# First attention: the VectorE program written out over 32 tiles, statistics aggregated in place, the split of the maxima one head step into the next tile

## What was changed

The loop over groups of four tiles on VectorE becomes straight code over all 32 tiles. `mx` gets a second buffer. The split of tile t's maxima is issued after the reduces of head step 0 of tile t+1, without a wait between its two operations and the count-up of `split_ready`. `bn_stats` of a finished tile moves from behind head step 6 to behind head step 3, `bn_aggr` from behind step 7 to behind step 4 and writes `mv` itself, so that the copy is gone; the reciprocal stays behind step 5. On TensorE only the first `turn_m` is issued later, within the lead-in.

```diff
--- before.py
+++ after.py
@@ -376,7 +376,7 @@
         vctx = [st.sb(f"vctx{u}", [P, W]) for u in range(2)]
         pr = [st.sb(f"pr{k}", [P, 2, W]) for k in range(2 * G)]
         raw = [st.sb(f"raw{u}", [P, 2, W]) for u in range(2)]
-        mx = st.sb("mx", [P, 2, G, I])
+        mx = [st.sb(f"mx{u}", [P, 2, G, I]) for u in range(2)]
         mhl = [st.sb(f"mhl{u}", [P, 2, G, 2, I], BF16) for u in range(2)]
         m_t = [st.sb(f"m_t{u}", [G * 2 * I, W], BF16) for u in range(2)]
         num = [st.sb(f"num{u}", [P, W]) for u in range(2)]
@@ -589,8 +589,8 @@
                     for i in range(I):
                         for gp in range(2):
                             pass_a(t, 0, t, i, gp)
-                    if t == 0:
-                        turn_m(0, 0, 1)
+                        if t == 1 and i == 1:
+                            turn_m(0, 0, 1)
 
                 def values_of_head_before(t, i, c):
                     n = I * t + i - 1
@@ -669,50 +669,48 @@
                 vec.sem_inc(a_free, 2)
                 c = Chain(vec, steps)
 
-                def maxima(t, u, between=()):
-                    for i in range(I):
-                        for gp in range(2):
-                            at(vec, a_ready, 16 * t + 2 * i + gp + 1)
-                            nc.vector.tensor_reduce(mx[:, :, 2 * gp:2 * gp + 2, i].rearrange("p c g -> p g c"), ps_a[gp][:], AX.X, ALU.max).then_inc(a_free, 1)
-                        if 0 <= i - I + len(between):
-                            c.join()
-                            between[i - I + len(between)]()
+                def reduce(t, i):
+                    for gp in range(2):
+                        at(vec, a_ready, 16 * t + 2 * i + gp + 1)
+                        nc.vector.tensor_reduce(mx[t % 2][:, :, 2 * gp:2 * gp + 2, i].rearrange("p c g -> p g c"), ps_a[gp][:],
+                                                AX.X, ALU.max).then_inc(a_free, 1)
+
+                def split_maxima(t):
+                    m, part = mx[t % 2], mhl[t % 2]
                     at(vec, m_turned, t + 1)
                     at(vec, a_free, 16 * t + 18)
-                    c.link(nc.vector.tensor_scalar(mhl[u][:, :, :, 0, :], mx[:], -1.0, None, ALU.mult))
-                    c.step(nc.vector.scalar_tensor_tensor(mhl[u][:, :, :, 1, :], mx[:], -1.0, mhl[u][:, :, :, 0, :], ALU.mult, ALU.subtract))
+                    c.link(nc.vector.tensor_scalar(part[:, :, :, 0, :], m[:], -1.0, None, ALU.mult))
+                    nc.vector.scalar_tensor_tensor(part[:, :, :, 1, :], m[:], -1.0, part[:, :, :, 0, :], ALU.mult, ALU.subtract).then_inc(split_ready, 1)
+
+                def invert(t):
+                    at(vec, nd_loaded[t % 2], ND * (t // 2) + ND + 1)
+                    nc.vector.reciprocal(den[t % 2][:], den[t % 2][:]).then_inc(den_inverted, 1)
+
+                def stats(t):
+                    at(vec, res_done, t + 3)
+                    c.step(nc.vector.bn_stats(env.st6[:, t % 4, :], env.x[:, t, :]))
+
+                def aggregate(t):
                     c.join()
-                    vec.sem_inc(split_ready, 1)
-
-                def invert(t, h, u):
-                    at(vec, nd_loaded[u], ND * h + ND + 1)
-                    nc.vector.reciprocal(den[u][:], den[u][:]).then_inc(den_inverted, 1)
-
-                def stats(t):
-
-                    def begin():
-                        at(vec, res_done, t + 3)
-                        c.step(nc.vector.bn_stats(env.st6[:, 0, :], flat(env.x[:, bass.ds(t, 1), :])))
-                    return [begin,
-                            lambda: [c.link(nc.vector.bn_aggr(env.st2[:, 0, :], env.st6[:, 0, :])),
-                                     c.step(nc.vector.tensor_copy(flat(env.mv[:, bass.ds(t, 1), :]), env.st2[:, 0, :]))]]
-
-                for t in range(AHEAD + 2):
-                    maxima(t, t % 2)
-                invert(0, 0, 0)
-                c.close()
-                with vec.Fori(0, LOOP) as r:
-                    for s in range(QUAD):
-                        h = 2 * r + (s + 1) // 2
-                        maxima(QUAD * r + s + 2 * AHEAD, s % 2,
-                               between=[lambda: invert(QUAD * r + s + 1, h, (s + 1) % 2)] + stats(QUAD * r + s))
-                        c.close()
-                for n in range(QUAD * LOOP, NT):
-                    if n + 1 < NT:
-                        invert(n + 1, (n + 1) // 2, (n + 1) % 2)
-                    for step in stats(n):
-                        c.join()
-                        step()
+                    c.step(nc.vector.bn_aggr(env.mv[:, t, :], env.st6[:, t % 4, :]))
+
+                for t in range(NT):
+                    for i in range(I):
+                        reduce(t, i)
+                        if i == 0 and t:
+                            split_maxima(t - 1)
+                        if i == 3 and t >= 2 * AHEAD:
+                            stats(t - 2 * AHEAD)
+                        if i == 4 and t >= 2 * AHEAD:
+                            aggregate(t - 2 * AHEAD)
+                        if i == 5 and t >= AHEAD + 1:
+                            invert(t - AHEAD - 1)
+                split_maxima(NT - 1)
+                for t in range(NT - 2 * AHEAD, NT):
+                    if t + 1 < NT:
+                        invert(t + 1)
+                    stats(t)
+                    aggregate(t)
                 c.close()
 
 
```

## The computation

```python
def _L0_xattn_ref(qkv, y):
    N_HEADS = 16
    bs, width, length = qkv.shape
    ch = width // N_HEADS
    q = qkv.reshape(bs * N_HEADS, ch, length)
    k = v = y.reshape(bs * N_HEADS, ch, -1)
    scale = 1.0 / math.sqrt(math.sqrt(ch))
    weight = jnp.einsum('bct,bcs->bts', q * scale, k * scale)
    weight = jax.nn.softmax(weight.astype(jnp.float32), axis=-1).astype(weight.dtype)
    a = jnp.einsum('bts,bcs->bct', weight, v)
    return a.reshape(bs, -1, length)
...
    x = x + _L0_xattn_ref(_layernorm(x, axis=-1), ctx_2048)
    x = x + _L0_ffn_ref(_layernorm(x, axis=-1), L0_ffn_A, L0_ffn_Bw, L0_ffn_Wg)
```

## Baseline

| | before |
|---|---|
| median of three runs | 3655.35 us |
| profiled execution, its own time | 3658.42 us |
| its span in the trace | 3656.7 us |
| TensorE busy in the span | 2967.7 us (81%) |
| VectorE busy in the span | 2109.2 us (58%) |
| 500 to 600 us: TensorE, VectorE, ScalarE, GpSimd busy | 94.20, 87.49, 71.58, 22.37 us |
| 500 to 600 us: granted TensorE clock | 0.97 |
| 700 to 800 us: TensorE, VectorE, GpSimd busy, clock | 96.71, 88.61, 5.83 us, 1.00 |
| TensorE's halt for the maxima in a tile with GpSimd quiet (at 515.45 us) | 0.40 us |
| VectorE's reduce of two heads' scores (L676) | 1.23 us, 512 of them |

### Profiler output for the unedited kernel

One profiled execution on the slowest core, in us unless ns is written; L12 is line 12 of the kernel. 1 busy time (PEld: TensorE's weight loads), 2 busy tenths in 40 slices (PEclk: granted clock), 3 DMA queues, 4 the chain that ended last, 5 costly groups with the idle time before them and its releaser, 6 DMA issues. The chain is left out here.

```text
span 3656.7 us, 73800 instructions
## 1 busy us (share of the span) xinstructions
PE 2967.7 (81%) x23362; PEld 2172.3 (59%) x23363; DVE 2109.2 (58%) x4949; ACT 1486.2 (41%) x3303; POOL 673.4 (18%) x674
## 2 busy tenths in 40 slices
PE   1899999998788467289967657958639999999999
PEld 0333333333677233266645446748539999999999
DVE  7888888884563488731156531163655555555554
ACT  0667777777222233133323314513333333333332
POOL 3112122200001366330131060165310000000000
PEclk9999999999899799579988578979879999999999
DMA  6123333321601100121122023431130000000000
GB/s 184 33 92 98 96 95 97 91 59 34 184 0 46 27 21 17 58 95 45 61 68 89 1 84 123 129 90 56 36 104 1 6 6 6 6 0 6 6 6 6
DMA packets 220430, 206.69 MB, mean 57 GB/s; under 512 B 44227, under 2 KB 200544, under 8 KB 220278
## 3 DMA queue, kind: packets, MB, share of 16 engines
q1 hardware_dynamic: 211062, 179.57, 16.5%
q0 software_dynamic: 9216, 25.12, 2.0%
HBM read 130.17 MB, written 79.04 MB: 57 GB/s over the span
## 5 line engine op out<-in xcount | busy, mean ns | idle before, releaser
L676 DVE TENSOR_REDUCE l0a_mx<-l0a_ps_a 128x4 f32<-128x1024 f32 x512 | 609.8, 1218 | 103.0 <-PE l0a_ps_a L556 90.7
L643 ACT ACTIVATE l0a_pr<-l0a_ps_e 128x512 f32<-128x512 f32 x1024 | 559.4, 595 | 211.0 <-PE l0a_ps_e L566 203.3
L3326 DVE SCALAR_TENSOR_TENSOR l3f_sg<-l3f_sg,l3f_wt,l3f_ps_u 128x96 f32<-128x96 f32 x1024 | 253.2, 309 | 304.5 <-ACT l3f_sg L918 304.5
L918 ACT ACTIVATE l3f_sg<-l3f_ps_g 128x384 f32<-128x384 f32 x256 | 125.9, 492 | 569.2 <-PE l3f_ps_u L831 568.8
L581 PE MATMUL l0a_ps_o<-l0a_pr,l0a_v 128*20 128x256 f32 x4096 | 329.6, 394 | 5.6 <-issue 5.5
L566 PE MATMUL l0a_ps_e<-l0a_q,l0a_k 128*128 128x256 bf16 x2048 | 321.7, 279 | 2.1 <-ACT l0a_pr L643 1.1
L831 PE MATMUL l3f_ps_g<-l3e_gate,l3f_xt 128*128 128x384 f32 x1536 | 316.7, 341 | 0.0
L831 PE MATMUL l3f_ps_u<-l3e_up,l3f_xt 128*128 128x384 f32 x1536 | 309.6, 336 | 0.0
L831 PE MATMUL l3f_ps_y<-l3e_down,l3f_ht 128*128 128x256 f32 x1536 | 306.0, 295 | 1.6 <-DVEq L983 1.6
L566 PEld LDWEIGHTS l0a_ps_e<-l0a_q,l0a_k 128*128 128x128 bf16 x2048 | 147.2, 98 | 234.2 <-ACT l0a_pr L643 182.2
L831 PEld LDWEIGHTS l3f_ps_u<-l3e_up,l3f_xt 128*128 128x128 f32 x1536 | 271.5, 188 | 0.0
(11 more groups left out here) (535 smaller groups left out, 5338.4 us busy)
## 6 DMA issues: line engine op xcount, KB each, us to landing
l0a_q<-l0a_qs SPq DMA_DIRECT2D x128, 96.0 KB
l0a_k<-l0a_ks SPq DMA_DIRECT2D x128, 96.0 KB
slots_in<-zero SPq DMA_DIRECT2D x1, 10240.0 KB, 32.8
l2e_xi<-slots_in SPq DMA_DIRECT2D x80, 128.0 KB, 2.1
slots_out<-l2e_yo SPq DMA_DIRECT2D x80, 128.0 KB, 1.7
l3w_raw<-l_grouped SPq DMA_DIRECT2D x16, 384.0 KB, 3.9
wbuf<-in_L_ffn_W_dram SPq DMA_DIRECT2D x4, 1408.0 KB, 12.5
l0a_o_rows<-l0a_raw SPq DMA_DIRECT2D x128, 40.0 KB
```

The costliest lines, as they stand in the source:

```text
L643: nc.scalar.activation(pr[(i % 2) * G + g][:], ps_e[g % 2][:], ACT.Exp).then_inc(e_done, 1)
L676: nc.vector.tensor_reduce(mx[:, :, 2 * gp:2 * gp + 2, i].rearrange("p c g -> p g c"), ps_a[gp][:], AX.X, ALU.max).then_inc(a_free, 1)
L918: nc.scalar.activation(sg[g % 2][:], ps_g[g % 2][:, 0:W], ACT.Silu).then_inc(sems.sg_ready, 1)
L3326: c.step(nc.vector.scalar_tensor_tensor(h[:, cols], sg[:, cols], w.wt[u][:, k:k + 1], ps[:, cols], ALU.mult, ALU.mult))
```

## Measured

Run time went down by 0.71%.

The changed kernel takes 3630.14 us, the median of four runs (3629.17 to 3632.53), against 3656.06 us before (now the median of four runs too): ratio 0.9929, 95% interval 0.9912 to 0.9946. That is 26 us less, half of the interval's width being about 6 us. The profiled pair differs by 29.3 us in its spans.

A forecast was written before the change was run, and what follows sets the result against it. TensorE was taken to set the pace in the first attention; 36 us from six groups, about 4 from eight quiet tiles and 1 from loop's end and tail gave 3655 - 41 = 3614 us, range 3600 to 3634.

The forecast's parts named there:

- about three pairs: First attention, TensorE after the longest halt: about three head pairs at 2.49 us instead of 1.42, an estimated 2.8 us.
- per four tiles that is 5.1 + 2.8 = 7.9 us: First attention, TensorE's loss per four tiles before the change: 5.1 us of halts plus 2.8 us of slower pairs.
- I keep a halt of 1.2 us there, and 0.7 in the tile that splits the queries: Halts left after the change: 1.2 us where splits meet GpSimd's 2.12 us operation, 0.7 in the query-splitting tile; 1.9 us together.
- 6.0 us a group: First attention: saving forecast per four tiles, 7.9 us of loss less the 1.9 us left.
- six such groups: First attention: six groups of four tiles, each saving 6.0 us, were to give 36 us.
- The eight tiles with quiet GpSimd give about 4: First attention: the eight tiles in which GpSimd is quiet were to save about 4 us.
- The strongest way to the other side: Moved splits wait out GpSimd's 2.12 us operation in two tiles of four, 10 us per group: 3668 us; slower: 0.03.

## Afterwards

### Why the prediction was right, and which terms of its sum were not

**The main cause.** The changed kernel is 26 us faster (3630.14 against 3656.06 us) because TensorE, which sets the pace, no longer stands still for the row maxima: it had stood there for longer than it must wait at that place for something else. The tiles come in groups of four, named here by what GpSimd does in them: nothing but the residual (quiet), splitting the next keys (key tile), applying the norm to the next queries, and splitting them (query tile). Before, the split of the maxima stood behind the reciprocal, the statistics and the copy without room between, and waits for GpSimd came on top: in the key tile at 530.67 us the copy took 0.98 us instead of 0.17, the second half of the split 1.03 instead of 0.22. TensorE then found both PSUM buffers of scores unreduced and stood still for 0.40 us in the quiet tile and 1.88, 1.52 and 1.29 us in the others. At the same place TensorE waits 0.74 us anyway, for ScalarE to empty the PSUM bank of the values, and that wait runs beside the halt; what the halts had above it cost 2.5 us a group. Behind the 1.88 us halt the granted clock fell to 0.50 (1.2 GHz) for about three pairs of heads, which cost 2.8 us more. After the change there is no halt for the maxima left once the lead-in (the work ahead of the steady tiles) is over, and the granted clock is 1.00 from 100 to 860 us.

The one part that brings most of this by itself is the split's place. With the split one head step later alone (and gone with it the wait for its end before its count-up), in the old loop and with the copy and the late statistics kept, the kernel took 3632.03 us, 24 us less. But it isn't the only way there: with everything but that move the kernel took 3636.44 us, 20 us less, and the intervals of the two ratios (0.9917 to 0.9950 and 0.9920 to 0.9953) overlap. The parts remove the same halts, so no share of the 26 us belongs to one of them.

**The direction and the mechanism held.** The prediction said that small VectorE operations pile up behind the reciprocal and that spreading them removes the halts; so it was. By the starts of the reciprocals, one group of four tiles fell from 102.39 us (506.39 to 608.78) to 97.18 us (486.91 to 584.09). The prediction put the reduced clock at 2.8 us a group, as "about three pairs" of 2.49 us; three whole ones would be 3 x (2.49 - 1.42) = 3.2. The trace before has two of 2.50 us and one of 2.08, 7.07 us for three (541.21 to 548.28), which is 2.8 us over 3 x 1.42. The key tile gives 28.22 - 24.33 = 3.9 us, of which 1.88 - 0.74 = 1.14 is halt and the other 2.8 is clock. TensorE's starts of the third and fourth pair behind the halt:

```profile
546.20 0.61 PE L556 MATMUL l0a_ps_a<-l0a_k,l0a_q 24*128 24x256 bf16 x4
...
548.28 0.39 PE L556 MATMUL l0a_ps_a<-l0a_k,l0a_q 24*128 24x256 bf16 x4
```

**The step that failed: "per four tiles that is 5.1 + 2.8 = 7.9 us".** The prediction took each halt at its full length, 5.1 us in a group. But beside each halt TensorE would have waited 0.74 us anyway, until ScalarE had emptied the values' PSUM bank. Only what a halt has above that counts: 1.14 in the key tile, 0.78 and 0.55 in the two query tiles and nothing in the quiet one, 2.5 us. With the clock's 2.8 this makes 5.3 us, and 102.39 - 97.18 = 5.2 was measured. The run that shows it is the one with the emptying issued earlier on ScalarE: on the changed kernel the tiles went from 24.28 to 23.65 us and the total to 3612.72 us, while on the kernel before the change the same edit moved nothing that can be measured (3654.01 us): there the quiet tiles fell by 0.74 - 0.40 = 0.34 us, and the others, where the clock stayed up, kept their 24.28 us plus the part of the halt above 0.74 (25.41, 25.06 and 24.81 us).

**"I keep a halt of 1.2 us there, and 0.7 in the tile that splits the queries"** failed as well, in the other direction. "There" is the key tile, where the moved split was forecast to meet GpSimd's longest operation. The collision came where it was forecast: in the trace after, the split lies at 519.92 us, 8.7 us behind the start of the reciprocal, and its second half took 2.15 us beside GpSimd's 2.13 us operation. But there is no halt for the maxima, since TensorE was waiting for the bank meanwhile. With the bank emptied earlier the collision did show, as 0.61 us in the key tile, and the query tile was 0.09 us longer than the quiet one. The two errors partly cancelled: 6.0 us a group was forecast, 5.2 measured. That these lie so near each other is luck; with the halts counted rightly and the kept ones left in, the sum would have given 5.3 - 1.9 = 3.4 us a group.

**The counts.** The prediction took six groups; "six such groups" were five, as the trace has five key tiles of 28.2 us or more; the first group's key split falls into the lead-in. "The eight tiles with quiet GpSimd give about 4" gave nothing: 24.28 us before and after (one of them 24.37 before, with a halt of 0.83 us), since their 0.40 us halt was under the 0.74. In the profiled pair the five groups give 27.7 us, the lead-in and one more tile 2.2; the last reciprocal starts 30.3 us earlier (882.13 against 912.40), the spans differ by 29.3, and the medians by 26. The interval of the ratio allows 20 to 32 us, so the last few microseconds between trace and medians are not explained and need not be.

**What the other parts gave.** The prediction had them in its sum as one, and they overlap. The written-out loop alone took 3642.34 us, 14 us less, and by more than the loop's end: the short operations behind the reduces took 0.99 us instead of 1.31. With the statistics and the copy put back into the changed kernel it took 3630.14 us, the same as the full change. So once the split is moved and the code straight, moving the statistics and dropping the copy bring nothing that can be measured. What early statistics without the copy would give in the old loop, with the split in its old place, was not tried.

**The strongest way to the other side** (the moved splits wait out GpSimd's longest operation in two tiles of four, halts over 2 us follow and the clock falls, 3668 us) was half right: the wait came, the halt and the clock did not.

### What to carry to other kernels

Before a halt is counted as a gain, look for the next wait at the same place of the same engine, in a stretch where the halt is already short: here the quiet tiles, at 24.28 us with a halt of 0.40 us and 0.27 us of another wait behind it, showed the floor before anything was changed. It helped here to put small operations of the engine that catches up where the pacing engine waits for a third one. The clock may fall behind a halt and cost more than the halt: 2.8 us beside 1.14 here. Try a part alone and also the whole without it: here the first gave 24 and the second 20 of 26 us, which neither run tells by itself. A wait listed under "issue" ahead of a multiply can be a wait for a PSUM bank to be emptied; the start of the multiply beside the end of the drain tells.

### What the runs showed of the hardware

- **TensorE's clock behind short halts.** It fell to 1.2 GHz for about three pairs of heads (2.5 us each instead of 1.42), or for one, which cost 2.8 us or about 1.5. In the kernel before, behind the halt that ended at 541.21 us, the granted clock is 0.50 from 541 to 546 us and 1.00 again from 548. Before the change it did so behind all five halts of 1.87 to 1.93 us and once behind one of 1.59; with straight code alone behind two of five of 1.77 to 1.82 us and none of 1.29 us or less; with the split put back behind one of five of 1.43 to 1.48 us; and on the kernel before with ScalarE's drain earlier behind four of five of about 1.9 us, three of five of 1.52 to 1.59 us and two of six of about 1.27 us. Past the lead-in it never did so in the profiles whose halts were all below 1.15 us. The length of the halt alone doesn't decide it, as one of 1.87 us left the clock up where one of 1.27 us did not; what else does is open.
- **Which VectorE operations wait for GpSimd.** The copy, the first split (`tensor_scalar`) and the second one (`scalar_tensor_tensor`, two SBUF inputs) each lasted until GpSimd's current operation ended, within 0.1 us: the first split with the statistics put back took 1.15 us (to 523.75, GpSimd's operation to 523.71), the second one after the change 2.15 us (to 522.29, GpSimd's to 522.20), instead of 0.18 to 0.23; the copy took 1.07 us instead of 0.17. `bn_aggr` took its 0.17 us, and the reduces, which read PSUM, kept their 1.2 us, beside running GpSimd operations. The Trainium skill, page "SBUF — State Buffer", section "Who interferes with whom", says that copy and `tensor_scalar` can take a port pair shared with GpSimd, that a VectorE instruction with two SBUF inputs contends as well with a GpSimd one that reads SBUF, that `tensor_reduce` never does on this chip, and that the one that comes second is blocked for the whole instruction of the first. This case's traces agree with all four by the numbers just given, though the reduces here don't read SBUF and so test the third only in part.
- **A loop's small operations.** From the start of the aggregate to the next reduce, in a quiet tile, VectorE took 1.31 us in the loop of the kernel before and 0.99 us with nothing changed but the loop written out. Which part of the loop (its addresses taken from registers, or its waits on values from registers) costs the 0.3 us was not tried.
